# Layer 2's self attention: heads side by side at full width, output made in turned form

## The chip, the core and the metric

One core of a Trainium2 chip. The metric is the device time of one execution in microseconds. TensorE does the matrix products and the turns (transposes), VectorE and ScalarE the elementwise work, GpSimd one small power function per layer norm, and SyncE (SP) issues most of the loads. Each engine runs its own list of instructions in order and waits on semaphores.

## What is computed

The reference is a small network of twelve layers on one tile of 128 tokens by 512 features, with a context of 2048 tokens. Each layer adds its result to x. The change touches the eighth of them, `_L2_attn_ref`, on the layer norm of x:

```python
q = (h @ wq.T).reshape(b, s, 32, 16).transpose(0, 2, 1, 3)
k = (h @ wk.T).reshape(b, s, 8, 16).transpose(0, 2, 1, 3)
v = (h @ wv.T).reshape(b, s, 8, 16).transpose(0, 2, 1, 3)
q = q * cos + _rotate_half(q) * sin
k = k * cos + _rotate_half(k) * sin
k, v = repeat(k, 4, axis=1), repeat(v, 4, axis=1)
scores = einsum('bhqd,bhkd->bhqk', q, k) / sqrt(16)
attn = softmax(where(causal, scores, NEG), axis=-1)
out = einsum('bhqk,bhkd->bhqd', attn, v)
return out.transpose(0, 2, 1, 3).reshape(b, s, 512) @ wo.T
```

The reference also picks blocks of tokens by their scores, but with 128 tokens every token is allowed. There are 32 query heads of 16 features in 8 groups of 4; a group shares one key and one value head. All is float32.

## The kernel before

Everything of one tensor fits one tile: 128 tokens on the partitions. A layer is a class with one method per engine (`sp`, `pe`, `act`, `dve`, `pool`), and the engines' lists are these methods called layer after layer. `Phase` numbers the events: `fill` and `filled` say that a PSUM bank holds a result, `drain`, `drained` and `room` that it has been read and may be written, `mark` and `done` tell of other steps. `Chain.link` (line 96) makes VectorE wait for its own last instruction.

`L2Attn` (lines 2415 to 2583) works like this. SP loads all weights and the rotation tables in one DMA (line 2447). TensorE turns the layer norm (line 239, helper `turn`), projects the queries (8 passes of 512 columns; one float32 product is two passes) and then keys and values (8 passes of 256 columns), both in `project` (line 246). VectorE rotates queries and keys (lines 2542 to 2546). Since a head has only 16 features, TensorE turns each head by itself to 16 partitions (line 2465): four heads in one bank, which ScalarE copies (lines 2520 and 2526). Two such blocks of queries and both of keys are made ahead of the loop.

The loop runs over the 8 groups. Its order on TensorE is written out by hand: scores of group g+1 (four products of a 16-row stationary and 128 columns, line 2482), the turn of the queries of group g+2 (line 2465), one unit of ahead work, then, once the exponential of g is done, the turn of its probabilities, and the product of the turned probabilities of g-1 with the values (stationary 128 x 128, 16 columns, line 2489). VectorE scales and masks (2561), takes the maximum (2564), subtracts it (2565) and sums the exponentials of the group before (2570). ScalarE makes the exponential (2530), copies a query block (2520), copies the turned probabilities (2535) and does its half of the ahead unit (307). Behind the loop the sums are inverted once for all 32 heads (2577), the result of all heads is scaled (2579), turned by TensorE, copied by VectorE (2581) and projected with `wo` (line 246); line 217 adds it to x.

The ahead work (`Ahead`, `k.ahead3`) belongs to layer 3's cross attention. Unit u is 8 passes of 512 or 384 columns on TensorE (line 297), a copy on ScalarE (307) and a store issued from ScalarE's queue (310). Layer 2's self attention hosts units 19 to 27, one ahead of its layer norm and one in each step of the loop; the next layer, `L2Ffn`, hosts unit 28. TensorE may start a unit only when ScalarE has emptied bank 5 of the unit before.

```python
for g in range(GROUPS + 1):
    scores(g + 1); turn16(f"qT{g + 2}", ...)
    k.ahead3.pe(pe, 20 + g)
    pe.wait_ge(*p.done(f"exp{g}"))
    self.turn(pe, k.ps(2 + g % 2), self.probs[g % 2], 4)
    attend(g - 1)
```

(The bounds of the steps and the other waits are left out here.)

Of the kernel before, what the change touches and what calls it, by code (L numbers as in the profile page):

```python
# [177 lines left out]
def heads(ap, h):  # L178
    return ap.rearrange("p (h n) -> p h n", h=h)
# [2235 lines left out]
class L2Attn(Layer):  # L2415
# [1 line left out]

    def __init__(self, k):  # L2420
        super().__init__(k)
        ev = [("load_pack", "load_pack1")] + LN_EVENTS + [("q", "0"), ("kv", "1"), ("v", "v_ready")]
        ev += [(f"kT{j}", "3") for j in range(2)]
        for g in range(GROUPS):
            ev += [(f"qT{g}", "4"), (f"a{g + 1}", "5")]
        for g in range(GROUPS):
            ev += [(f"s{g}", "01"[g % 2]), (f"shift{g}", "shift"), (f"exp{g}", "exp"), (f"pT{g}", "23"[g % 2])]
        self.y = self.p = Phase(k, [("a0", "5")] + ev + [("o", "6"), ("oT", "4"), ("y", "7")])
# [4 lines left out]
        self.wo = pack_[:, C_L2A["wo"]].rearrange("p (o n) -> p o n", o=DC)  # L2433
        self.cos, self.sin = pack_[:, C_L2A["cos"]], pack_[:, C_L2A["sin"]]
        w = k.area("work")
        self.qn, self.tmp, self.kn, self.tmpk, self.v = w[:, 0:512], w[:, 512:1024], w[:, 1024:1152], w[:, 1152:1280], w[:, 1280:1408]
        self.qT, self.kT = w[0:HD2, 1536:5632], w[0:HD2, 5632:6656]
        self.probs = [w[:, 6656:7168], w[:, 7168:7680]]
        self.pT = [w[:, 7680:8192], w[:, 8192:8704]]
        self.on, self.oT = w[:, 8704:9216], w[:, 9216:9728]  # L2440
        self.max, self.sum, self.inv = k.small[:, 0:4], k.small[:, 16:48], k.small[:, 48:80]

    def sp(self, sp):
        k = self.k
        if "L1a" in k.layers:
            sp.wait_ge(*k.layers["L1a"].y.drained("y"))
        sp.dma_start(k.area("pack1", 0, C_L2A["all"]), k.dram["l2a"]).then_inc(self.p.mark("load_pack"), 16)

    def pe(self, pe):
        k, p = self.k, self.p  # L2450
        k.ahead3.pe(pe, 19)
        self.ln_pe(pe, p)
        pe.wait_ge(*p.drained("ln"))
        pe.wait_ge(*p.loaded("load_pack"))
        pe.wait_ge(*p.room("q"))
        self.project(pe, k.ps(0), self.wq, D).then_inc(p.fill("q"), 1)
        pe.wait_ge(*p.room("kv"))
        self.project(pe, k.ps(1), self.wkv, 256).then_inc(p.fill("kv"), 1)
        pe.wait_ge(*p.drained("q"))

        def turn16(name, bank, src, first):
            pe.wait_ge(*p.room(name))
            for j in range(4):
                c = (first + j) * HD2
                last = pe.transpose(k.ps(bank)[0:HD2, j * P:(j + 1) * P], src[:, c:c + HD2], k.ident)
            last.then_inc(p.fill(name), 1)

        for g in range(2):
            turn16(f"qT{g}", 4, self.qn, 4 * g)
        pe.wait_ge(*p.drained("kv"))  # L2470
        for j in range(2):
            turn16(f"kT{j}", 3, self.kn, 4 * j)
        pe.wait_ge(*p.done("v"))
        pe.wait_ge(*p.drained("kT1"))
        pe.wait_ge(*p.room("o"))

        def scores(g):
            pe.wait_ge(*p.drained(f"qT{g}"))
            pe.wait_ge(*p.room(f"s{g}"))
            for h in range(4):  # L2480
                c = 4 * g + h
                last = pe.matmul(k.ps(g % 2)[:, h * P:(h + 1) * P], self.qT[:, c * P:(c + 1) * P], self.kT[:, g * P:(g + 1) * P], start=True, stop=True)
            last.then_inc(p.fill(f"s{g}"), 1)

        def attend(g):
            pe.wait_ge(*p.drained(f"pT{g}"))
            for h in range(4):
                c = 4 * g + h
                last = pe.matmul(k.ps(6)[:, c * HD2:(c + 1) * HD2], self.pT[g % 2][:, h * P:(h + 1) * P], self.v[:, g * HD2:(g + 1) * HD2], start=True, stop=True)
            if g == GROUPS - 1:  # L2490
                last.then_inc(p.fill("o"), 1)

        scores(0)
        for g in range(GROUPS + 1):
            if g + 1 < GROUPS:
                scores(g + 1)
            if g + 2 < GROUPS:
                turn16(f"qT{g + 2}", 4, self.qn, 4 * (g + 2))
            if g < GROUPS:
                k.ahead3.pe(pe, 20 + g)  # L2500
                pe.wait_ge(*p.done(f"exp{g}"))
                pe.wait_ge(*p.room(f"pT{g}"))
                self.turn(pe, k.ps(2 + g % 2), self.probs[g % 2], 4).then_inc(p.fill(f"pT{g}"), 1)
            if g >= 1:
                attend(g - 1)
        pe.wait_ge(*p.drained("o"))
        pe.wait_ge(*p.room("oT"))
        self.turn(pe, k.ps(4), self.on, DC).then_inc(p.fill("oT"), 1)
        pe.wait_ge(*p.drained("oT"))
        pe.wait_ge(*p.room("y"))  # L2510
        self.project(pe, k.ps(7), self.wo, D, src=heads(self.oT, DC)).then_inc(p.fill("y"), 1)

    def act(self, act):
        k, p = self.k, self.p
        k.ahead3.act(act, 19)
        self.ln_act(act, p)

        def queries_T(g):
            act.wait_ge(*p.filled(f"qT{g}"))
            act.activation(self.qT[:, 512 * g:512 * g + 512], k.ps(4)[0:HD2, :], ACT.Copy).then_inc(p.drain(f"qT{g}"), 1)  # L2520

        queries_T(0)
        queries_T(1)
        for j in range(2):
            act.wait_ge(*p.filled(f"kT{j}"))
            act.activation(self.kT[:, 512 * j:512 * j + 512], k.ps(3)[0:HD2, :], ACT.Copy).then_inc(p.drain(f"kT{j}"), 1)
        for g in range(GROUPS + 1):
            if g < GROUPS:
                act.wait_ge(*p.done(f"shift{g}"))
                act.activation(self.probs[g % 2], self.probs[g % 2], ACT.Exp).then_inc(p.mark(f"exp{g}"), 1)  # L2530
            if g + 2 < GROUPS:
                queries_T(g + 2)
            if g >= 1:
                act.wait_ge(*p.filled(f"pT{g - 1}"))
                act.activation(self.pT[(g - 1) % 2], k.ps(2 + (g - 1) % 2), ACT.Copy).then_inc(p.drain(f"pT{g - 1}"), 1)
            if g < GROUPS:
                k.ahead3.act(act, 20 + g)

    def rotate(self, v, src, out, tmp, n):
        both = lambda ap: ap.rearrange("p (h s n) -> p h s n", s=2, n=8)  # L2540
# [5 lines left out]
        return v.tensor_tensor(out, out, tmp, ALU.add)  # L2546

    def dve(self, v):
        k, p = self.k, self.p
        self.ln_dve(v, p)  # L2550
        v.wait_ge(*p.loaded("load_pack"))
        v.wait_ge(*p.filled("q"))
        self.rotate(v, k.ps(0), self.qn, self.tmp, 32).then_inc(p.drain("q"), 1)
        v.wait_ge(*p.filled("kv"))
        v.tensor_copy(self.v, k.ps(1)[:, P:2 * P]).then_inc(p.mark("v"), 1)
        self.rotate(v, k.ps(1)[:, 0:P], self.kn, self.tmpk, 8).then_inc(p.drain("kv"), 1)

        def shift(g):
            pr = heads(self.probs[g % 2], 4)
            v.wait_ge(*p.filled(f"s{g}"))  # L2560
            v.scalar_tensor_tensor(out=pr, in0=heads(k.ps(g % 2), 4), scalar=float(HD2) ** -0.5, in1=every_head(k.causal, 4),
                                   op0=ALU.mult, op1=ALU.add).then_inc(p.drain(f"s{g}"), 1)
            v.wait_ge(*p.drained(f"s{g}"))
            k.link(v.reduce_max(self.max, pr, AX_X))
            v.tensor_tensor(pr, pr, per_head(self.max, P), ALU.subtract).then_inc(p.mark(f"shift{g}"), 1)

        def total(g):

            v.wait_ge(*p.done(f"exp{g}"))
            k.link(v.reduce_sum(self.sum[:, 4 * g:4 * g + 4], heads(self.probs[g % 2], 4), AX_X))  # L2570

        for g in range(GROUPS + 1):
            if g < GROUPS:
                shift(g)
            if g >= 1:
                total(g - 1)
        k.link(v.reciprocal(self.inv, self.sum))
        v.wait_ge(*p.filled("o"))
        v.tensor_tensor(heads(self.on, 32), heads(k.ps(6), 32), per_head(self.inv, HD2), ALU.mult).then_inc(p.drain("o"), 1)
        v.wait_ge(*p.filled("oT"))  # L2580
        v.tensor_copy(self.oT, k.ps(4)).then_inc(p.drain("oT"), 1)
        v.wait_ge(*p.filled("y"))
        self.add_output(v, p)

# [467 lines left out]
```

## Time and profile before

| | us |
|---|---|
| median of 3 runs | 1761.32 (1760.25 to 1762.34) |
| the profiled execution | 1758.48 |
| its span, first to last instruction | 1756.7 |
| TensorE busy | 1676.2 (95%) |
| VectorE busy | 995.3 (57%) |
| ScalarE busy | 447.6 (25%) |
| mean granted TensorE clock | 0.988 |

The profile is one execution; its own time stands beside its span, and the difference of 1.8 us lies around the first and last instruction. A busy TensorE is not one at its peak, because passes overlap and their ends are modelled. A granted clock of 1.00 is 2.4 GHz and one of 0.50 is 1.2 GHz. PE is TensorE's matrix work, PEld its weight loads, DVE VectorE, ACT ScalarE, POOL GpSimd, SPq SyncE's DMA queue. `wide` is banks 0 to 3 of PSUM, `bank` banks 4 to 7, `mem` the one large SBUF tensor.

### The profile page before, as it was taken

Reading aid. Unit: us, or ns where it says so; the run is one execution under the profiler, and the core shown is the slowest. Engines: PE = TensorE matmul, PEld = TensorE weight load, DVE = VectorE, ACT = ScalarE, POOL = GpSimd, SP = SyncE. Lnnn points to the kernel's source line nnn. Section 1 sums busy time; section 2 is a strip of 40 time slices with the busy share of each in tenths; the row PEclk is TensorE's granted clock in tenths of the full one; section 3 lists DMA queues with packets and bytes.
Section 4 is the critical chain, followed back from the end, with each engine's and each line's share of the span. In section 5 each row is a group of like instructions: output and inputs, shape, how many; then the busy total and the mean of one; then the engine's idle time right before and its main releaser. Section 6 shows DMA issues by size and latency. Waiting matters only on the chain.

```text
span 1756.7 us, 22542 instructions
## 1 busy us (share of the span) xinstructions
PE 1676.2 (95%) x8608; PEld 1133.4 (65%) x8608; DVE 995.3 (57%) x1693; ACT 447.6 (25%) x896; POOL 60.3 (3%) x75
## 2 busy tenths in 40 slices
PE   8999889999999999999999999899999999999996
PEld 4455444466767566777677776565667778677774
DVE  2234322358888537667666766443276666766654
ACT  1311111134242311132023213221122333223320
POOL 0000010000000000000000000000100011000100
PEclk9999999999999999999999999999999999999998
DMA  9155640146767251121222213160211211212033
GB/s 352 60 186 169 215 162 1 37 184 266 280 268 281 109 198 43 49 90 43 63 76 66 66 54 114 51 245 23 92 51 52 78 56 52 78 48 91 27 165 139
DMA packets 68826, 205.34 MB, mean 117 GB/s; under 512 B 4120, under 2 KB 52248, under 8 KB 52768
## 3 DMA queue, kind: packets, MB, share of 16 engines
q1 hardware_dynamic: 32800, 186.66, 29.4%
q10 hardware_dynamic: 35968, 17.83, 3.4%
q8 instruction: 45, 0.74, 0.2%
q14 instruction: 13, 0.11, 0.0%
HBM read 188.42 MB, written 16.06 MB: 116 GB/s over the span
## 4 chain that ended last, share of the span: by engine, by line
PE 81%; DVE 10%; ACT 4%; issue 4%; ACTq 1%; POOL 0%; DVEq 0%; POOLq 0%
PE wide L246 13%; PE bank L246 12%; PE wide L2121 12%; PE wide L2180 10%; PE bank L297 7%; PE wide L297 4%; PE wide L1138 4%; PE bank L1190 3%; PE bank L1751 3%; DVE mem L2365 3%; PE bank L239 3%; ACT mem L2286 2%; PE bank L598 1%; PE bank L1170 1%; PE wide L239 1%
## 5 line engine op out<-in xcount | busy, mean ns | idle before, releaser
L246 PE MATMUL bank<-mem 128*128 128x128 f32 (+2 forms) x1576 | 315.2, 356 | 7.2 <-ACT mem L234 5.6
L246 PEld LDWEIGHTS bank<-mem 128*128 128x128 f32 x1576 | 211.3, 194 | 100.3 <-issue 90.3
L246 PE MATMUL wide<-mem 128*128 128x128 f32 (+2 forms) x1360 | 259.9, 344 | 1.7 <-ACT mem L234 1.1
L2180 PE MATMUL wide<-mem 128*128 128x129 f32 x2048 | 247.5, 276 | 6.9 <-ACT mem L2286 6.9
L2180 PEld LDWEIGHTS wide<-mem 128*128 128x128 f32 x2048 | 237.2, 192 | 19.4 <-ACT mem L2286 9.7
L2121 PE MATMUL wide<-mem 128*128 128x512 f32 x512 | 243.3, 600 | 4.3 <-issue 2.4
L246 PEld LDWEIGHTS wide<-mem 128*128 128x128 f32 x1360 | 186.2, 192 | 89.6 <-issue 84.9
L2339 DVE TENSOR_TENSOR mem<-wide,mem 128x512 f32<-128x512 f32 x256 | 176.4, 691 | 115.1 <-PE wide L2121 112.4
L2365 DVE TENSOR_TENSOR mem<-mem 128x2048 f32<-128x2048 f32 (+1 forms) x80 | 144.0, 1858 | 52.0 <-ACT mem L2280 52.0
L297 PE MATMUL bank<-mem 128*128 128x512 f32 (+1 forms) x344 | 148.7, 579 | 3.9 <-issue 3.9
L2121 PEld LDWEIGHTS wide<-mem 128*128 128x128 f32 x512 | 86.8, 190 | 95.3 <-issue 56.8
L2286 ACT ACTIVATE mem<-mem 128x2048 f32<-128x2048 f32 (+1 forms) x80 | 125.5, 1569 | 48.5 <-DVE mem L2365 46.9
L2350 DVE TENSOR_TENSOR mem<-mem 128x1024 f32<-128x1024 f32 x96 | 117.6, 1225 | 3.3
L297 PEld LDWEIGHTS bank<-mem 128*128 128x128 f32 x344 | 66.5, 198 | 71.4 <-issue 61.5
L239 PE MATMUL bank<-mem 128*128 128x128 f32 x464 | 72.8, 278 | 24.4 <-DVE mem L212 8.7
L239 PEld LDWEIGHTS bank<-mem 128*128 128x128 f32 x464 | 55.1, 142 | 58.7 <-issue 31.4
L307 ACT ACTIVATE mem<-wide 128x512 f32<-128x512 f32 (+1 forms) x21 | 12.3, 587 | 292.1 <-PE wide L297 287.0
L1138 PE MATMUL wide<-mem 128*128 128x128 f32 x640 | 73.9, 277 | 0.0
L297 PE MATMUL wide<-mem 128*128 128x512 f32 (+1 forms) x168 | 73.6, 583 | 0.0
L1138 PEld LDWEIGHTS wide<-mem 128*128 128x128 f32 x640 | 73.3, 195 | 0.0
L1310 DVE SCALAR_TENSOR_TENSOR mem<-mem 128x128 f32<-128x128 f32 x240 | 69.4, 347 | 2.0
L307 ACT ACTIVATE mem<-bank 128x512 f32<-128x512 f32 (+1 forms) x43 | 24.2, 562 | 154.7 <-PE bank L297 154.2
(292 smaller groups left out, 1482.1 us busy)
## 6 DMA issues: line engine op xcount, KB each, us to landing
mem<-in_l1a SPq DMA_DIRECT2D x16, 2048.0 KB, 7.4
mem<-in_l1a SPq DMA_DIRECT2D x8, 2560.0 KB, 8.7
mem<-in_l2x SPq DMA_DIRECT2D x16, 1024.0 KB, 5.0
mem<-in_l3x SPq DMA_DIRECT2D x16, 1024.0 KB, 4.9
mem<-in_l0a SPq DMA_DIRECT2D x8, 1536.0 KB, 6.3
mem<-in_l0a SPq DMA_DIRECT2D x8, 1024.0 KB, 5.0
l2x_values<-mem ACTq DMA_DIRECT2D x32, 256.0 KB, 2.4
mem<-scan_cs SPq DMA_DIRECT2D x8, 1024.0 KB, 6.9
```

The source lines that it names most:

```text
L239: last = pe.transpose(out[:, j * P:(j + 1) * P], src[:, j * P:(j + 1) * P], self.k.ident)
L246: last = pe.matmul(out[:, 0:n], src[:, o, :], w[:, o, :], start=start and o == 0, stop=stop and o == DC - 1)
L297: last = pe.matmul(out, k.ctxT[:, o, t * P:(t + 1) * P], self.wv[:, o, 0:n], start=o == 0, stop=o == DC - 1)
L1138: last = pe.matmul(out[:, j * P:(j + 1) * P], self.wx[:, o, t * P:(t + 1) * P], k.xnT[:, o, :], start=o == 0, stop=o == DC - 1)
L1190: last = pe.matmul(k.ps(7), self.yT[:, t * P:(t + 1) * P], self.wout[:, t, :], start=False, stop=stop and t == XT - 1, skip_group_check=True)
L1310: last = v.scalar_tensor_tensor(out=out, in0=src, scalar=w(t, 3 - j), in1=out, op0=ALU.mult, op1=ALU.add)
L2121: pe.matmul(self.k.ps(t % 2), self.keysT[:, t * P:(t + 1) * P], self.qT, start=True, stop=True).then_inc(ph.fill(f"s{t}"), 1)
L2180: last = pe.matmul(k.ps(2 + h // 2)[:, h % 2 * (P + 1):(h % 2 + 1) * (P + 1)], self.probsT[:, c:c + P], self.values[:, t, :], start=t == 0 ...
L2286: act.activation(block, block, ACT.Exp).then_inc(ph.mark(f"exp{j}"), 1)
L2339: v.tensor_tensor(heads(tile(t), PER_GROUP), heads(k.ps(t % 2), PER_GROUP), every_head(self.mask[:, t * P:(t + 1) * P], PER_GROUP), ALU.ad ...
L2350: k.link(v.tensor_tensor(pair, tile(0, 2) if t == 3 else pair, tile(t - 1, 2), ALU.max))
L2365: v.tensor_tensor(block, block, every_head(self.mrow, b - a), ALU.subtract).then_inc(ph.mark(f"shift{j}"), 1)
```

## The change

Heads are put side by side so that the products use all 128 rows.

- The queries are stored as `by_head`: block j (of 4) holds head j of all eight groups, 8 x 16 columns. Four whole turns make them `qT`, in which the partitions are (group, feature).
- The keys are turned once as a whole (partitions: group, feature) and spread: column block g of `spread_keys` holds the keys on the 16 partitions of group g and zeros elsewhere. `own`, a sum over pieces of the identity, is the 0/1 mask for it. One product with 512 moving columns then gives the scores of head j for four groups.
- The values are spread in the same way (`spread_values`, zeroed and filled by eight copies of 16 columns) and are the stationary side, with the turned probabilities as the 128 moving columns; the products of all groups add up in bank 6, which so holds the output in turned form.
- The output is already turned, so the last turn goes, and with it the scaling of the result. The probabilities are normalised instead, in each step: sum, reciprocal and multiply (`norm(i)`), and TensorE's turn waits for `norm(i)` where it waited for the exponential.
- The projections change places (keys and values first), the ahead units stand elsewhere, and the single load becomes ten: queries', keys' and values' weights; the tables; eight for `wo`, whose rows are put in the new order.

There are again 8 steps of four heads (`STEPS = 2 * PER_GROUP`).

```diff
@@ sp
-        sp.dma_start(k.area("pack1", 0, C_L2A["all"]), k.dram["l2a"]).then_inc(self.p.mark("load_pack"), 16)
+        sp.dma_start(k.area("pack1", 0, C_L2A["wkv"].stop), src[:, 0:C_L2A["wkv"].stop]).then_inc(p.mark("load_pack"), 16)
+        sp.dma_start(self.tab, src[:, tab]).then_inc(p.mark("load_tab"), 16)
+        for g in range(GROUPS):
+            rows_ = wo[HALF * (g % 2):HALF * (g % 2 + 1), g // 2, :].rearrange("(j d) n -> d j n", d=HD2)
+            sp.dma_start(self.wo[HD2 * g:HD2 * (g + 1), :, :], rows_).then_inc(p.mark(f"load_wo{g}"), 16)
@@ pe
+        self.project(pe, k.ps(1), self.wkv, 256).then_inc(p.fill("kv"), 1)
...
         self.project(pe, k.ps(0), self.wq, D).then_inc(p.fill("q"), 1)
...
+        self.turn(pe, k.ps(3), self.kn, 1).then_inc(p.fill("kT"), 1)
+        k.ahead3.pe(pe, 20)
...
+        self.turn(pe, k.ps(4), self.by_head, PER_GROUP).then_inc(p.fill("qT"), 1)
+
+        def scores(i):
+            pe.wait_ge(*p.room(f"s{i}"))
+            pe.matmul(k.ps(i % 2), self.qT[:, (i // 2) * P:(i // 2 + 1) * P], self.spread_keys[:, (i % 2) * 512:(i % 2 + 1) * 512],
+                      start=True, stop=True).then_inc(p.fill(f"s{i}"), 1)
+
+        def attend(i):
+            pe.wait_ge(*p.drained(f"pT{i}"))
+            out = k.ps(6)[:, (i // 2) * P:(i // 2 + 1) * P]
             for j in range(4):
+                g = 4 * (i % 2) + j
+                last = pe.matmul(out, self.spread_values[:, g * P:(g + 1) * P], self.pT[i % 2][:, j * P:(j + 1) * P], start=i == 0 and j == 0,
+                                 stop=i == self.STEPS - 1 and j == 3, skip_group_check=True)
+            return last
...
         scores(0)
+        for i in range(self.STEPS):
+            if i + 1 < self.STEPS:
+                scores(i + 1)
+                k.ahead3.pe(pe, 21 + i)
+            pe.wait_ge(*p.done(f"norm{i}"))
+            pe.wait_ge(*p.room(f"pT{i}"))
+            self.turn(pe, k.ps(2 + i % 2), self.probs[i % 2], 4).then_inc(p.fill(f"pT{i}"), 1)
+            if i >= 1:
+                attend(i - 1)
+        attend(self.STEPS - 1).then_inc(p.fill("oT"), 1)
         pe.wait_ge(*p.drained("oT"))
+        pe.wait_ge(*p.loaded(f"load_wo{GROUPS - 1}"))
@@ act
+        act.wait_ge(*p.filled("qT"))
+        act.activation(self.qT, k.ps(4), ACT.Copy).then_inc(p.drain("qT"), 1)
+        k.ahead3.act(act, 20)
+        for i in range(self.STEPS + 1):
...
+                act.activation(self.probs[i % 2], self.probs[i % 2], ACT.Exp).then_inc(p.mark(f"exp{i}"), 1)
...
+                act.activation(self.pT[(i - 1) % 2], k.ps(2 + (i - 1) % 2), ACT.Copy).then_inc(p.drain(f"pT{i - 1}"), 1)
+            if i + 1 < self.STEPS:
+                k.ahead3.act(act, 21 + i)
+        act.wait_ge(*p.filled("oT"))
+        act.activation(self.oT, k.ps(6), ACT.Copy).then_inc(p.drain("oT"), 1)
@@ dve
+        k.link(v.reduce_sum(self.own, heads(k.ident, GROUPS), AX_X))
+        k.link(v.memset(self.spread_values, 0.0))
...
+        for g in range(GROUPS):
+            c = slice(g * HD2, (g + 1) * HD2)
+            last = v.tensor_copy(diagonal[:, g, c], k.ps(1)[:, P:2 * P][:, c])
...
+        v.tensor_tensor(heads(self.spread_keys, GROUPS), every_head(k.ps(3)[:, 0:P], GROUPS), per_head(self.own, P), ALU.mult).then_inc(p.drain("kT"), 1)
...
+        def norm(i):
+
+            pr = heads(self.probs[i % 2], 4)
+            v.wait_ge(*p.done(f"exp{i}"))
+            k.link(v.reduce_sum(self.sum, pr, AX_X))
+            k.link(v.reciprocal(self.inv, self.sum))
+            v.tensor_tensor(pr, pr, per_head(self.inv, P), ALU.mult).then_inc(p.mark(f"norm{i}"), 1)
+
+        for i in range(self.STEPS + 1):
+            if i < self.STEPS:
+                shift(i)
+            if i >= 1:
+                norm(i - 1)
```

`shift(i)` is as before: scale and mask, maximum, subtract.

## Rows read from the trace of the kernel before

**Rows 1.** the page, the chain that ended last, by engine

```profile
PE 81%; DVE 10%; ACT 4%; issue 4%; ACTq 1%; POOL 0%; DVEq 0%; POOLq 0%
```

**Rows 2.** the chain of waits in order of time, one step of the loop (start us, us, what)

```profile
1172.23 1.08 PE wide L2482 x8
1173.31 0.54 PE bank L2465 x4
1173.85 2.58 PE bank L297 x8
1176.43 0.44 PE wide L239 x4
1176.87 0.80 PE bank L2489 x8
```

**Rows 3.** groups of instructions from 1138 to 1211 us: VectorE's scale and mask

```profile
L2561 DVE SCALAR_TENSOR_TENSOR mem<-wide,mem 128x512 f32<-128x512 f32 x8 | 5.5, 691 | 22.2 <-PE wide L2482 22.2
```

**Rows 4.** VectorE in order of time (start us, us, engine, line, tiles)

```profile
1136.78 0.17 DVE L1963 RECIPROCAL mem<-wide 128x2 f32<-128x2 f32 x1 [8.17 <-PE wide L2180]
...
1173.42 0.69 DVE L2561 SCALAR_TENSOR_TENSOR mem<-wide,mem 128x512 f32<-128x512 f32 x1 [2.71 <-PE wide L2482]
...
1174.86 0.69 DVE L2565 TENSOR_TENSOR mem<-mem 128x512 f32<-128x512 f32 x1
1175.47 0.68 DVE L2570 TENSOR_REDUCE mem<-mem 128x4 f32<-128x512 f32 x1
...
1199.54 0.69 DVE L2570 TENSOR_REDUCE mem<-mem 128x4 f32<-128x512 f32 x1 [1.64 <-ACT mem L2530]
1200.26 0.35 DVE L2577 RECIPROCAL mem<-mem 128x32 f32<-128x32 f32 x1
```

**Rows 5.** the chain of waits: runs of passes, and what followed one

```profile
1126.20 10.55 PE wide L2180 x92
...
1147.53 3.71 PE wide L246 x8
...
1151.34 0.42 DVE mem L2542
...
1206.73 5.41 PE bank L246 x8
```

**Rows 6.** the chain of waits around the loop's start; then ScalarE and VectorE at its end

```profile
1152.79 0.70 DVE mem L2546
...
1157.90 2.61 PE wide L2482 x16
...
1161.46 4.89 PE bank L297 x8
...
1197.88 0.49 ACT L307 ACTIVATE mem<-bank 128x384 f32<-128x384 f32 x1 [3.05 <-PE bank L297]
...
1198.81 0.63 ACT L2530 ACTIVATE mem<-mem 128x512 f32<-128x512 f32 x1 [0.44 <-ACT mem L307]
...
1202.72 0.60 ACT L2535 ACTIVATE mem<-wide 128x512 f32<-128x512 f32 x1 [0.44 <-ACT mem L307]
...
1212.17 0.69 DVE L217 TENSOR_TENSOR mem<-bank,mem 128x512 f32<-128x512 f32 x1 [5.49 <-PE bank L246]
```

**Rows 7.** stretches: length, busy us (instructions) of PE, PEld, DVE, ACT, POOL; clock; DMA

```profile
230.70:237.00 6.30, 3.66 (x22) 2.36 (x21) 4.56 (x13) 0.87 (x2) 1.19 (x1) 1.00 0.35 113
...
1159.20:1166.00 6.80, 6.80 (x19) 4.19 (x18) 4.51 (x7) 1.11 (x2) 0.00 (x0) 0.50 1.01 428
...
1203.50:1206.90 3.40, 1.76 (x13) 1.43 (x14) 1.38 (x2) 0.00 (x0) 0.00 (x0) 1.00 0.12 35
...
1217.20:1220.60 3.40, 3.40 (x9) 1.85 (x9) 1.88 (x10) 0.30 (x2) 0.00 (x0) 0.50 0.00 0
```

**Rows 8.** SP's issue of the layer's load; then its size and landing time

```profile
1088.22 0.43 SPq L2447 DMA_DIRECT2D mem<-in_l2a  x1
...
mem<-in_l2a SPq DMA_DIRECT2D x1, 2568.0 KB, 11.1
```

More of the change, by code:

```diff
@@ L2415 @@
 class L2Attn(Layer):
+    STEPS = 2 * PER_GROUP
     def __init__(self, k):
         super().__init__(k)
[L2422 to L2428, printed above, removed]
+        ev = [("load_pack", "load_pack1"), ("load_tab", "load_l2a_rope")] + [(f"load_wo{g}", "load_l2a_out") for g in range(GROUPS)]
+        ev += LN_EVENTS + [("kv", "1"), ("q", "0"), ("v", "v_ready"), ("kT", "3"), ("qT", "4")]
+        for i in range(self.STEPS):
+            ev += [(f"s{i}", "01"[i % 2]), (f"shift{i}", "shift"), (f"exp{i}", "exp"), (f"norm{i}", "norm"), (f"pT{i}", "23"[i % 2])]
+        units = [(f"a{j}", "5") for j in range(GROUPS + 1)]
+        self.y = self.p = Phase(k, units + ev + [("oT", "6"), ("y", "7")])
         for j in range(GROUPS + 1):
@@ L2473, in pe @@
-        pe.wait_ge(*p.done("v"))
[L2474 to L2491, printed above, removed]
@@ L2493, in pe @@
-        scores(0)
[L2494 to L2505, printed above, removed]
@@ L2506, in pe @@
[L2506 to L2508 removed]
+        pe.wait_ge(*p.room("qT"))
+        self.turn(pe, k.ps(4), self.by_head, PER_GROUP).then_inc(p.fill("qT"), 1)
[3 more added lines that the diff above has]
+                      start=True, stop=True).then_inc(p.fill(f"s{i}"), 1)
@@ new lines, in pe @@
+        pe.wait_ge(*p.drained("qT"))
+        pe.wait_ge(*p.done("v"))
+        pe.wait_ge(*p.room("oT"))
+        scores(0)
+        for i in range(self.STEPS):
+            if i + 1 < self.STEPS:
[6 more added lines that the diff above has]
+                attend(i - 1)
@@ L2516, in act @@
         self.ln_act(act, p)
[L2518 to L2537, printed above, removed]
+        act.wait_ge(*p.filled("qT"))
[3 more added lines that the diff above has]
+            if i < self.STEPS:
+                act.wait_ge(*p.done(f"shift{i}"))
+                act.activation(self.probs[i % 2], self.probs[i % 2], ACT.Exp).then_inc(p.mark(f"exp{i}"), 1)
+            if i >= 1:
+                act.wait_ge(*p.filled(f"pT{i - 1}"))
+                act.activation(self.pT[(i - 1) % 2], k.ps(2 + (i - 1) % 2), ACT.Copy).then_inc(p.drain(f"pT{i - 1}"), 1)
[3 more added lines that the diff above has]
+        act.activation(self.oT, k.ps(6), ACT.Copy).then_inc(p.drain("oT"), 1)
     def rotate(self, v, src, out, tmp, n):
@@ L2567, in total @@
[L2567 to L2579, printed above, removed]
@@ new lines, in dve @@
+        last.then_inc(p.mark("v"), 1)
+        self.rotate(v, k.ps(1)[:, 0:P], self.kn, self.tmpk, GROUPS)
+        v.tensor_tensor(self.kn, self.kn, self.tmpk, ALU.add).then_inc(p.drain("kv"), 1)
+        v.wait_ge(*p.filled("q"))
+        self.rotate(v, k.ps(0), self.qn, self.tmp, GROUPS * PER_GROUP)
+        split = lambda ap: ap.rearrange("p (g j d) -> p g j d", g=GROUPS, j=PER_GROUP)
+        turned = self.by_head.rearrange("p (j g d) -> p g j d", g=GROUPS, j=PER_GROUP)
+        v.tensor_tensor(turned, split(self.qn), split(self.tmp), ALU.add).then_inc(p.drain("q"), 1)
@@ new lines, in dve, with shift @@
+        v.wait_ge(*p.filled("kT"))
+        v.tensor_tensor(heads(self.spread_keys, GROUPS), every_head(k.ps(3)[:, 0:P], GROUPS), per_head(self.own, P), ALU.mult).then_inc(p.drain("kT"), 1)
+        def shift(i):
+            pr = heads(self.probs[i % 2], 4)
+            v.wait_ge(*p.filled(f"s{i}"))
+            v.scalar_tensor_tensor(out=pr, in0=heads(k.ps(i % 2), 4), scalar=float(HD2) ** -0.5, in1=every_head(k.causal, 4),
+                                   op0=ALU.mult, op1=ALU.add).then_inc(p.drain(f"s{i}"), 1)
+            v.wait_ge(*p.drained(f"s{i}"))
+            k.link(v.reduce_max(self.max, pr, AX_X))
+            v.tensor_tensor(pr, pr, per_head(self.max, P), ALU.subtract).then_inc(p.mark(f"shift{i}"), 1)
```

54 lines of the change are left out of this document (20 added, 34 removed).

## The prediction, made before the result was known

> **What bounds the kernel now.** The page comes first: the chain that ended last lies on TensorE for 81% of the span, on VectorE for 10% [rows 1]. The share is an average over twelve layers, so what layer 2's self attention is worth is read inside its own stretch, from 1147.5 us, where its projections start, to 1212.17 us, where its output is added. There the chain shows the same step again and again: the scores of a group (1.08), the turn of 16-wide queries (0.54), one unit of ahead work (2.58), the turn of the probabilities (0.44), the product with the values (0.80), together 5.44 us [rows 2]. Nothing but TensorE stands in it: here TensorE is the bound, and VectorE waits 22.2 us over seven steps for the next scores [rows 3]. So a microsecond taken from TensorE in a step counts now, but only until VectorE's own loop becomes longer than TensorE's. That is the question of this change.
>
> **TensorE alone, per step.** Scores were 8 passes (4 products, each float32 product being 2) of 128 columns and 16 rows, 1.08 us; they become 2 passes of 512 columns. A pass of 384 columns takes 2.58 / 8 = 0.32 us [rows 2], so one of 512 takes 0.43 and the scores 0.86. The query turn (0.54) leaves the loop. The value product was 8 passes of 16 columns (0.80) and becomes 8 of 128; 92 passes of 129 columns took 10.55 us, 0.115 each [rows 5], so 0.92. With ahead work and turn as before: 0.86 + 2.58 + 0.44 + 0.92 = 4.80 us, 0.64 less than 5.44. If TensorE stayed the bound, that would be the gain of each step.
>
> **VectorE's new work is put on the path.** Before, TensorE turned the probabilities once the exponential was done; the sums were taken beside that and applied once, at the end. Now the turn waits for `norm(i)`, and VectorE runs `norm(i)` behind `shift(i+1)`, which waits for scores i+1. So each step has a loop through both engines. From the start of scores i+1: scores 0.86; until VectorE sees them 0.22 (at least the 0.11 from the chain's 1172.23 + 1.08 to VectorE's start at 1173.42; after 512-column passes 0.27, as 1147.53 + 0.10 + 8 x 0.43 = 1151.07 against 1151.34; I take a value nearer the second, the kin of the new scores) [rows 2, 4, 5]; scale and mask plus maximum 1.44, subtract 0.61 to the next start; sum 0.72 to the start of the reciprocal; reciprocal 0.20 (a small one took 0.17, and the link behind it is 0.03; the 128x32 one took 0.35, which is the upper end); multiply 0.69, as the 512-column subtract; to TensorE 0.05 [rows 4]. That is 4.79 us to the turn. TensorE has been through with the scores and the ahead work after 0.86 + 2.58 = 3.44, so it stands idle 1.35 us in each step. Then the turn 0.54 (0.44 and 0.10 for the first weights after a wait) and the value product 0.92, and scores i+2 follow: **6.25 us a step against 5.44**. The change makes TensorE's work shorter and the step longer by 0.81. VectorE itself is busy some 3.7 of the 6.25 us, so nothing else queues there; ScalarE's exponential i and copy i-1 are ready a step early.
>
> **The head.** Before, scores 0 start at 1157.90 [rows 6]: four query turns and copies and two of keys stand one behind the other. After: keys and values are projected first, 8 x 0.215 = 1.72 from 1147.63, to 1149.35. VectorE copies eight 16-wide values and rotates the keys while the queries are projected (8 x 0.43, to 1152.79): hidden, as is the zeroing and the sum over the identity before it, by TensorE's turn and ScalarE's copy of the norm; if that cover were gone each would cost at most about 1.4 us (twice a 512-column operation). The key turn is 0.11, ahead work 20 runs to 1155.48. The query rotation takes 2.15 (1151.34 to 1152.79 + 0.70) [rows 5, 6], from 1153.01 to 1155.16, hidden under the ahead work; so is the spreading of the keys, 1024 columns, at most 2 x 0.69, to 1156.55. The query turn ends at 1155.91, ScalarE's copy of 0.60 at 1156.73, scores 0 start at 1156.78: **1.1 us earlier**. Then comes the first wait: scores 0 and 1 end at 1158.60, ahead work at 1161.18, while VectorE does shift 0, shift 1 and norm 0, 2.05 + 2.05 + 1.61 from 1157.96: TensorE waits until 1163.72, 2.5 us. With turn 0, scores 2 start at 1164.26.
>
> Before, this same stretch ran at the lower clock: from 1159.2 to 1166.0 the granted clock is 0.50, 1.2 GHz [rows 7], after five microseconds of 16-row turns and waits; the ahead work that takes 2.58 elsewhere took 4.89 there [rows 6]. I take this stretch to be at 2.4 GHz after the change, since the ahead work now fills those waits. This is where the longer steps are paid for: turn, scores and ahead work were slow, and now nothing is.
>
> **The tail.** Five steps of 6.25 bring scores 7 to 1195.51, turn 6 to 1200.30 and value product 5 to 1201.76. Exponential 7 stands on ScalarE behind ahead unit 27 (copy, DMA issue: 0.93 us from one start to the other [rows 6]), which is filled at 1199.15: the exponential ends at 1200.71, norm 7 (1.61) at 1202.35, turn 7 at 1202.94, value products 6 and 7 at 1204.78. After 0.22 ScalarE's copy (0.60) ends at 1205.60, where the kernel before had VectorE's scaling, a turn and a VectorE copy. The output product starts at 1205.65. Before it took 5.41 us, where the same 8 passes of the query projection took 3.71 [rows 5]: four of its passes fell into a low stretch. I take 3.71 and 0.10 to VectorE: the addition starts at 1209.46 instead of 1212.17 [rows 6].
>
> **The sum: -2.7 us.** By parts: scores 0 1.1 earlier; from there to the output product 48.87 us where it was 48.83, so the seven longer steps use up what the clock and the shorter tail give; the product itself 1.6 shorter. The loads change from one DMA to ten. The one issue took 0.43 us and landed after 11.1, at 1099 [rows 8]; ten of about that issue time are out by 1093, and even if each of the eight small ones took 11.1 alone, one behind the other, all would be there by 1188, ahead of the use at 1205; the queries' part is first. Behind them SP only waits for the end of layer 2's cross attention, so this costs nothing. The profiled execution took 1758.48 us, 2.8 less than the median of 1761.32; I subtract from the median: **1758.6**.
>
> **Open prices.** The reciprocal and the links (0 to +0.15 a step, +1), visibility after a product (0.11 to 0.27, from -0.8 to +0.4 over all), the output product at the low clock (+1.7). Low stretches are as long as those seen, 3.4 or 6.8 us [rows 7], and each full one costs 1.7 us of TensorE's work (5.41 against 3.71).
>
> **Rivals.**
> 1. *The next layer keeps the full clock.* The stretch 1217.2 to 1220.6, at 0.50 [rows 7], lies behind the layer norm of the next layer. All of that moves by 2.7 us, and whether the fall meets it again is a matter of where it lands. If it does not, another 1.7 is gained: -4.4, 1756.9. For it: such a stretch does not come after every layer norm (none at 1147). Chance 0.26.
> 2. *The first wait brings the clock down.* 2.5 us of waiting near 1161 to 1163.7 are about as empty as 1203.5 to 1206.9, where TensorE was busy 1.76 of 3.4 us before the clock fell [rows 7]. One low stretch then doubles turn 0 and scores 2 (+1.4) and the rest hides: -1.3, 1760.0. Chance 0.18.
> 3. *Slower: the wait in every step brings the clock down.* If each of the steps 1 to 6 had one low stretch behind its wait of 1.35, turn, value product and scores, all on the path, would lose 1.7 a step: 10.2 - 2.7 = +7.5, 1768.8. It ends above +0.2% from four such stretches on (6.8 - 2.7 = 4.1). Against it: from 230.7 to 237.0 TensorE was busy 3.66 of 6.3 us, with the clock at 1.00 [rows 7], less than the 4.9 of 6.25 here. Chance 0.06. The Trainium skill ("TensorE: Matmul & The Clock Gate", A second HAM failure mode: psum-queue depth-cycling) speaks for it: frequent micro-idles between groups of matmuls make the clock oscillate. By that rule the change is slower; the row at 230.7 does not bear it out.
> 4. *TensorE stays the bound.* Were `norm` ready under the ahead work, a step would be 4.8 and five steps give 5 x 1.45 more: -10, 1751.4. The code's order speaks against it. Chance 0.04.
> 5. *The normal path costs more than counted*, 0.2 to 0.3 a step over eight steps: -0.7, 1760.6. Chance 0.10.
>
> The forecast itself, -2.7, has 0.36. From -2.7 with rival 1 on one side and 2, 5 and the scatter of the runs shown (2 us) on the other, the range is 1755.3 to 1762.3. Faster or slower by over 0.2% means 3.5 us, about what a measurement can tell. Faster: most of rival 1 (0.22), rival 4 (0.04), and 0.15 of the forecast and others by their scatter: 0.41. Slower: rival 3 and a tail, 0.06. The rest, 0.53, within it.
>
> **What would show it.** A step of 6.25 us between starts of scores, with TensorE idle 1.3 to 1.4 before the turn and the releaser VectorE's normalising multiply; a first wait of 2.5; scores 0 1.1 us earlier; clock 1.00 from 1159 to 1166 and in the output product; the output product beginning near 1205.7. Wrong would be a step near 4.8 (the loop through VectorE not binding), a step over 7 with clock 0.50 in it, a wait for `load_l2a_out`, or the layer ending within 0.5 us of 1212.

## The result and the profile after

The changed kernel takes 1755.91 us (median of 8 runs, 1754.0 to 1760.62) where the kernel before takes 1761.44 (8 runs, 1758.9 to 1764.51). The ratio is 0.9973, with a 95% interval of 0.9960 to 0.9985: 4.8 us less, between 2.6 and 7.0 (the two medians alone are 5.5 apart). A second set of the same kernel gave a median of 1755.23 and a ratio of 0.996 (0.9947 to 0.9973). The forecast was 1758.6, 2.7 us less.

The two profiles tell less by their spans than by this layer. The profiled execution of the changed kernel was its longest (1760.62 us, span 1758.8), because the seven layers ahead took 1148.41 us instead of 1143.82. Their code is the same. The ten loads of the change are issued within them, but do not explain it: nine edited versions of the changed kernel with the same ten loads, below, reach this layer after 1141.9 to 1145.2 us. So the measure of this study is the layer itself: from its first norm instruction (line 208) to that of the next layer. In the timeline after, of VectorE:

```profile
1148.41 0.69 DVE L208 BATCH_NORM_STATS2 mem<-mem 128x6 f32<-128x512 f32 x1
...
1214.26 0.69 DVE L208 BATCH_NORM_STATS2 mem<-mem 128x6 f32<-128x512 f32 x1
```

That is 65.85 us. Before, the same instruction stood at 1143.82 and at the row here:

```profile
1212.89 0.69 DVE L208 BATCH_NORM_STATS2 mem<-mem 128x6 f32<-128x512 f32 x1
```

which is 69.07 us. The layer is 3.2 us shorter, and the next layer takes 36.0 in both.

One step of the changed loop, in the chain of waits in order of time (start us, us, what); it answers to [rows 2]:

```profile
1179.77 0.66 PE wide L239 x4
1180.43 0.89 PE bank L2485 x8
1181.32 0.88 PE wide L2477 x2
1182.22 0.70 DVE mem L2561
1182.95 0.70 DVE mem L2564
1183.67 0.69 DVE mem L2565
1184.36 0.61 DVE mem L2571
1184.99 0.19 DVE mem L2572
1185.20 0.70 DVE mem L2573
1185.95 0.66 PE wide L239 x4
```

This is one of the steps from the second on. Before, the chain stayed on TensorE; now it crosses to VectorE after the scores (line 2477) and comes back to the turn (line 239). From turn to turn are 6.18 us; between the first two turns, which have no value product (line 2485) between them, are 5.28. The ahead work (line 297) is not in it any more: it runs beside VectorE. The groups of instructions of the stretch show the same wait from both sides; the first answers to [rows 3]:

```profile
L2561 DVE SCALAR_TENSOR_TENSOR mem<-wide,mem 128x512 f32<-128x512 f32 x8 | 5.5, 691 | 15.8 <-PE wide L2477 15.8
...
L239 PE MATMUL wide<-mem 128*128 128x128 f32 x33 | 5.5, 286 | 10.1 <-DVE mem L2573 10.1
```

VectorE still waits for scores, and TensorE now waits 10.1 us in all for line 2573, the normalising multiply: 2.38 at the first turn, 1.18 to 1.19 in six steps, 0.58 at the last.

The places where the layer begins and ends, again in the chain; they answer to [rows 5, 6]:

```profile
1152.11 5.44 PE wide L246 x16
...
1161.40 1.11 PE wide L2477 x2
...
1168.32 0.66 PE wide L239 x4
...
1206.61 0.66 PE wide L239 x4
...
1209.80 3.71 PE bank L246 x8
...
1213.54 0.70 DVE mem L217
```

Everything is 4.58 us later than before, as 1152.11 against 1147.53 shows. Taken off that: scores 0 start at 1156.82 (forecast 1156.78), turn 0 at 1163.74 (1163.72), turn 7 at 1202.03 (1202.40), the output product at 1205.22 (1205.65), the addition at 1208.96 (1209.46; before 1212.17). Stretches of the same profile, with the granted clock third from the end, as in [rows 7]:

```profile
1157.60:1161.40 3.80, 3.07 (x13) 1.75 (x12) 3.22 (x6) 0.69 (x2) 0.00 (x0) 1.00 1.03 418
1163.80:1170.60 6.80, 4.42 (x16) 2.40 (x15) 4.98 (x10) 2.35 (x4) 0.00 (x0) 1.00 1.01 418
1170.60:1207.00 36.40, 28.70 (x132) 18.03 (x131) 22.08 (x38) 10.21 (x18) 0.00 (x0) 1.00 0.26 88
1209.80:1213.50 3.70, 3.70 (x9) 1.79 (x10) 0.00 (x0) 0.00 (x0) 0.00 (x0) 1.00 0.00 0
1218.80:1222.20 3.40, 3.40 (x7) 1.68 (x7) 1.90 (x10) 0.30 (x2) 0.00 (x0) 0.50 0.00 0
```

From the head through the loop to the output product the clock is 2.4 GHz. The low stretch in the next layer is there as before.

### The profile page after: what moved, and what is told of

Its sections match the earlier page's. It is cut to its first block, busy times and chain, and to the rows that moved or that the text cites. A ratio compares the mean times of both kernels' runs of the same rounds, so it can differ in the third digit from the quotient of the medians.

```text
span 1758.8 us, 22355 instructions
## 1 busy us (share of the span) xinstructions
PE 1670.9 (95%) x8521; PEld 1125.4 (64%) x8521; DVE 1003.6 (57%) x1716; ACT 444.0 (25%) x888; POOL 59.9 (3%) x75
## 4 chain that ended last, share of the span: by engine, by line
PE 79%; DVE 11%; ACT 4%; issue 4%; DMA 1%; ACTq 1%; POOL 0%; DVEq 0%; POOLq 0%
PE wide L246 13%; PE bank L246 12%; PE wide L2121 12%; PE wide L2180 10%; PE bank L297 6%; PE wide L297 4%; PE wide L1138 4%; PE bank L1190 3%; PE bank L1751 3%; DVE mem L2365 3%; PE bank L239 3%; ACT mem L2286 2%; PE wide L239 1%; PE bank L1170 1%; PE bank L598 1%
## 5 line engine op out<-in xcount | busy, mean ns | idle before, releaser
L239 PEld LDWEIGHTS bank<-mem 128*128 128x128 f32 x464 | 55.5, 143 | 58.2 <-issue 31.6
```

The source lines that it names most:

```text
L239: last = pe.transpose(out[:, j * P:(j + 1) * P], src[:, j * P:(j + 1) * P], self.k.ident)
```

## The experiments

All are the changed kernel or the kernel before with small edits. "Layer" is the measure above, from one profile each; the ratio is that of whole runs to the kernel before, run beside each set. By the two measures the gains differ by up to 3.8 us, in both directions, so what a small edit does is read from the layer, and a layer is one profile.

| kernel | layer us | median us | ratio (95%) |
|---|---|---|---|
| before, two profiles | 69.07, 69.07 | 1761.4 | 1 |
| changed, two profiles | 65.85, 65.84 | 1755.9, 1755.2 | 0.9973, 0.9960 |
| a_swap | 62.29 | 1753.0 | 0.9947 (0.9930 to 0.9964) |
| a_three | 57.97 | 1748.8 | 0.9927 (0.9911 to 0.9942) |
| a_more | 68.22 | 1763.2 | 1.0008 (0.9997 to 1.0019) |
| a_nonorm | 58.64 | 1750.0 | 0.9943 (0.9924 to 0.9961) |
| b_head | 68.50 | 1764.5 | 1.0016 (1.0001 to 1.0032) |
| a_nohead, two profiles | 67.88, 68.84 | 1760.0 | 0.9991 (0.9977 to 1.0005) |
| a_best | 61.33 | 1752.2 | 0.9946 (0.9928 to 0.9965) |
| a_exp | 55.82 | 1747.1 | 0.9932 (0.9913 to 0.9951) |
| a_spread | 54.96 | 1747.7 | 0.9934 (0.9913 to 0.9954) |

### Is the step a loop through both engines?

**a_swap.** Only the place of the scores changes.

```diff
-                scores(i + 1)
                 k.ahead3.pe(pe, 21 + i)
...
             self.turn(pe, k.ps(2 + i % 2), self.probs[i % 2], 4).then_inc(p.fill(f"pT{i}"), 1)
+            if i + 2 < self.STEPS:
+                scores(i + 2)
             if i >= 1:
                 attend(i - 1)
```

> The changed kernel with one thing in another place: the scores of step i+2 are issued right behind the turn of step i, ahead of the value product of step i-1, which then runs beside VectorE. Theory (each step is a loop through both engines): the value product, 0.9 us, leaves the loop, so the step falls from 6.18 to about 5.3 us; over five steps 4.4 us, of which about 0.9 comes back at the end because ahead unit 27 and so the last exponential come later: 3.6 us less than the changed kernel, 6.8 less than the kernel before. Rival (TensorE's own work sets the step and the clock explains the rest): nothing moves, since TensorE does the same work, within 0.3 us.

The layer took 62.29 us, 3.56 less than the changed kernel, with the same instructions. In the chain, the scores now stand right behind the turn, and the next turn comes 5.28 us later:

```profile
1179.68 0.66 PE wide L239 x4
1180.34 0.87 PE wide L2477 x2
...
1184.96 0.66 PE wide L239 x4
```

The value product left the loop, as the first theory says; had TensorE's own work set the step, nothing could have moved.

**a_more.** One VectorE copy of 512 columns more in `norm`, to a tile that nobody reads.

```diff
             k.link(v.reciprocal(self.inv, self.sum))
+            v.tensor_copy(self.k.area("work", 7168, 7680), pr)
             v.tensor_tensor(pr, pr, per_head(self.inv, P), ALU.mult).then_inc(p.mark(f"norm{i}"), 1)
```

> The changed kernel with one more 512-column copy on VectorE ahead of each normalising multiply, to a tile that nobody reads. Theory: norm is on the path of every step, so each step grows by 0.6 to 0.7 us, 6.18 to 6.8 or 6.9, and the layer by eight times that, about 5.2 us. Rival (VectorE has room, since it is busy 3.7 of 6.2 us): no more than 0.7 us over the layer.

The layer grew by 2.37 us, under half of what was expected and over three times the rival's. VectorE's timeline tells why:

```profile
1176.33 0.18 DVE L2572 RECIPROCAL mem<-mem 128x4 f32<-128x4 f32 x1
1176.54 0.43 DVE L2573 COPY mem<-mem 128x512 f32<-128x512 f32 x1
...
1176.88 0.69 DVE L2574 TENSOR_TENSOR mem<-mem 128x512 f32<-128x512 f32 x1
```

The copy costs 0.34 us to the start of the multiply, not 0.6 to 0.7: from SBUF to SBUF this float32 copy took 0.43 where the two-operand operation took 0.69. The step is 6.51 (scale and mask at 1173.56 and 1180.07) where it was 6.18: all of the added time is on the path. The mechanism held; the price of a copy was taken from the wrong kind of row.

**a_nonorm.** The reciprocal and the multiply are left out, so the probabilities are not divided by their sum, and the turn waits for the exponential.

```diff
-            pe.wait_ge(*p.done(f"norm{i}"))
+            pe.wait_ge(*p.done(f"exp{i}"))
...
-            k.link(v.reciprocal(self.inv, self.sum))
-            v.tensor_tensor(pr, pr, per_head(self.inv, P), ALU.mult).then_inc(p.mark(f"norm{i}"), 1)
```

> The changed kernel without the reciprocal and the normalising multiply; the turn of the probabilities waits for the exponential, as before the change, and the division of the probabilities by their sum is left out. Theory: the first wait goes (2.5 us), each step is TensorE's 4.8 us (1.37 less, over some six steps), 11 us less in the layer: 65.9 to about 54.8. Rival (the steps are long for another reason, such as the products over 128 rows): the step stays at 6.2.

The step fell to 4.77 us (0.44, 0.89, 0.86 and 2.58), so the products over 128 rows are not what makes it long. But the layer took 58.6, not 54.8. The chain shows the missing four microseconds:

```profile
1155.68 11.60 DMA l3x_values<-mem
...
1168.00 4.51 PE bank L297 x8
...
1173.84 0.86 PE wide L2477 x2
1174.70 2.58 PE bank L297 x8
```

ScalarE's part of ahead unit 22 could not start, because its staging buffer was still being stored, until 11.60 us after the issue. TensorE waited 2.03 us for it; and the eight passes behind that wait, 2.58 us elsewhere, took 4.51, because TensorE's clock fell right behind the wait (0.50 from 1168.3 to 1171.7). The late store is met again below.

### Can the longer step be had back?

**a_three.** A third buffer for the probabilities, and scores two steps ahead.

```diff
-        self.probs = [w[:, 5120:5632], w[:, 5632:6144]]
+        self.probs = [w[:, 5120:5632], w[:, 5632:6144], w[:, 6144:6656]]
...
         scores(0)
+        scores(1)
         for i in range(self.STEPS):
+            if i + 2 < self.STEPS:
+                scores(i + 2)
             if i + 1 < self.STEPS:
-                scores(i + 1)
                 k.ahead3.pe(pe, 21 + i)
```

> The changed kernel with three buffers for the probabilities in place of two, and the scores issued two steps ahead of their use, so that VectorE has the whole step for shift and norm. Theory: VectorE's 3.7 us are hidden behind TensorE's 0.86 + 2.58 + 0.44 + 0.92 = 4.8, the step is 4.8 us and the wait before each turn is gone; from turn 0 to turn 6 about 27 us instead of 36, of which some 1.3 comes back at the last exponential: 7.7 us less than the changed kernel, 10.9 less than before. Rival (VectorE or ScalarE is the bound, or the products at full width run slower than 0.115 us a pass): the step stays above 5.5 us. Rival (the busier TensorE changes nothing because the clock falls elsewhere): a stretch at 0.50 inside the loop.

The layer took 57.97 us where 58.2 was expected, and the chain of a step is on TensorE alone again:

```profile
1174.05 0.89 PE bank L2485 x8
1174.94 0.86 PE wide L2477 x2
1175.80 2.58 PE bank L297 x8
1178.38 0.44 PE wide L239 x4
1178.82 0.89 PE bank L2485 x8
```

0.89 + 0.86 + 2.58 + 0.44 = 4.77 us, against the 4.80 that the prediction gave for TensorE alone. This version is 12.9 us faster than the kernel before (10.2 to 15.7).

**a_best.** On top of it, unit 22 is moved into the first wait, and the exponential is issued ahead of ScalarE's part of the unit.

```diff
+        k.ahead3.pe(pe, 21)
         for i in range(self.STEPS):
             if i + 2 < self.STEPS:
                 scores(i + 2)
-            if i + 1 < self.STEPS:
-                k.ahead3.pe(pe, 21 + i)
+                k.ahead3.pe(pe, 22 + i)
```

(and the same shift of the units on ScalarE, where the exponentials move as shown for a_exp below)

> The kernel with three buffers and scores two steps ahead, with ahead unit 22 moved from the last step into the first wait (so units 23 to 27 too move one step up) and each exponential issued ahead of ScalarE's part of the ahead unit. Theory: the first wait of 1.3 to 2.4 us is filled, and at the end the last exponential no longer stands behind ahead unit 27, so that turn 7 follows turn 6 after about 1.7 us instead of 3.5; the first turn comes 0.9 later. Sum: 2.2 us less in the layer than the kernel with three buffers (58.0 to 55.8), 13 less than before. Rival (the step is now bound by VectorE, or the fall of the clock in the next layer takes it back): no difference from the kernel with three buffers within 0.5 us.

Neither: the layer took 61.33 us, 3.4 more than a_three. In the chain:

```profile
1157.68 11.64 DMA l3x_values<-mem
...
1170.04 5.46 PE bank L297 x8
```

A store of 192 KB, issued at 1157.68 (unit 20), landed 11.64 us later. Before that time eight loads of 1 MB each for the next layer's experts, and two of 1.25 MB together for the layer after it, had been issued on SP's queue; the DMA engines moved 414 to 416 GB/s from 1148 to 1170. Unit 22 uses unit 20's buffer. Moved up by one step it ran into that store: TensorE waited 3.35 us for ScalarE, and its clock was at 0.50 from 1168.9 to 1175.6, so the eight passes of line 297 took 5.46 us. ScalarE's wait is in the changed kernel too, 3.81 us, where nobody waits for ScalarE; from the timeline after, the issue of unit 20's store and the copy of unit 22:

```profile
1161.71 0.37 ACTq L310 DMA_DIRECT2D l3x_values<-mem  x1
...
1173.42 0.49 ACT L307 ACTIVATE mem<-bank 128x384 f32<-128x384 f32 x1 [3.81 <-DMA l3x_values<-mem]
```

It falls in with what the Trainium skill says ("DMA: Bandwidth & Descriptors", Issuing engines are not separate DMA queues): transfers started by different engines run on the same 16 DMA engines and interleave. The store left from ScalarE's queue and the loads from SP's, and it took 11.64 us beside them.

**a_exp.** a_three with the change on ScalarE alone, the units where they were.

```diff
+        exp(0)
         for i in range(self.STEPS + 1):
-            if i < self.STEPS:
-                act.wait_ge(*p.done(f"shift{i}"))
-                act.activation(self.probs[i % 3], self.probs[i % 3], ACT.Exp).then_inc(p.mark(f"exp{i}"), 1)
+            if i + 1 < self.STEPS:
+                exp(i + 1)
             if i >= 1:
...
             if i + 1 < self.STEPS:
                 k.ahead3.act(act, 21 + i)
```

> The kernel with three buffers, ahead units where they were, and on ScalarE each exponential issued ahead of its part of the ahead unit. Theory: the last exponential no longer waits for unit 27, turn 7 follows turn 6 after 1.3 us instead of 3.5, and the layer takes 2.1 us less than 58.0, about 55.9; the unit that waited for a late store stays off the path. Rival (the copy of the turned probabilities, now behind the next exponential, comes late): the step grows over 4.8 us.

The layer took 55.82 us, as expected (about 55.9). At the end of the chain the last two turns (line 239) stand 1.33 apart, with one value product between them:

```profile
1189.20 0.44 PE wide L239 x4
1189.63 0.89 PE bank L2485 x8
1190.53 0.44 PE wide L239 x4
```

**a_spread.** a_best, with the loads of the next layer's experts handed out one at a turn; the two loads for layer 3 stand behind them in SP's list and so come later too.

```diff
         for j in range(self.SLOTS):
+            sp.wait_ge(*k.layers["L2a"].y.filled(f"pT{j}"))
             self.load_expert(sp, j)
```

> The kernel with ahead unit 22 in the first wait, which took 61.3 us, with one thing changed in the next layer: SP issues the load of expert j only after turn j of this layer, instead of all eight at once ahead of it. Theory (the store of unit 20 lands 11.6 us late because 8 MB of experts are ahead of it on the DMA engines, and unit 22 waits for its buffer): the stores land within 5 us, ScalarE waits for none, and the layer takes 55.8 us. Rival (the store is slow by itself, or the queue of ScalarE is): ScalarE's wait of 5.9 us stays and the layer takes 61 us.

The layer took 54.96 us where a_best took 61.33. Unit 20's store now landed after 2.0 us, and line 307 waited for TensorE only; its issue, with size and landing time, and then the wait:

```profile
l3x_values<-mem ACTq DMA_DIRECT2D x1, 192.0 KB, 2.0
...
ACT mem L307 <- PE bank L297: 21.6, 8, 6.4
```

So the loads were the cause of the late store. The other stores did not all land within 5 us, though: the median was 5.6 and the longest 11.9, only no longer where a buffer was wanted. The layer came out 0.8 us below the 55.8 expected. By whole runs a_exp and a_spread can't be told apart, nor from a_three: their intervals lie over one another. All three beat both kernels.

### What keeps the clock up in the head?

**b_head.** The kernel before, with the ahead unit of the head alone.

```diff
         self.project(pe, k.ps(1), self.wkv, 256)
+        k.ahead3.pe(pe, 20)
         pe.wait_ge(*p.drained("q"))
```

(and units 21 to 27 one step earlier, on both engines)

> The kernel before with one part of the change alone: ahead unit 20 is moved from the loop to the place behind the projections, where it fills TensorE's waits, and the units 21 to 27 move one step up. Theory of the clock: the stretch at 1.2 GHz behind the head goes away, scores and ahead work there run at full speed, and the loop has one unit less: 3 to 3.5 us less than the kernel before, as much as the whole change brings, with no product at full width. Rival (the low stretch stays because turns and products of 16 rows keep the engine as good as idle): 0 to 1 us less. Rival (the head only grows by the unit's 2.6 us, which the loop gives back): no difference.

The layer took 68.50 us, 0.6 less; whole runs took 2.8 us more (0.2 to 5.6). The low stretch did not go, it shrank to 3.3 us, and the one at the layer's end grew to 6.8:

```profile
1161.20:1164.50 3.30, 3.30 (x7) 1.79 (x6) 3.13 (x5) 1.11 (x2) 0.00 (x0) 0.50 1.01 417
1202.10:1208.90 6.80, 6.02 (x10) 2.53 (x9) 0.69 (x1) 0.00 (x0) 0.00 (x0) 0.50 0.00 0
```

But this version does not fill the waits that matter. The unit covers the rotation of the queries; behind it TensorE still waits for ScalarE's copies between the 16-row turns (1.17, 0.72 and 0.72 us). In the last 4.9 us ahead of the first scores, first in the kernel before, then in b_head, TensorE was busy for the same share:

```profile
1153.00:1157.90 4.90, 2.25 (x16) 1.22 (x17) 1.50 (x7) 2.24 (x4) 0.00 (x0) 1.00 1.02 419
```

```profile
1153.60:1158.45 4.85, 2.24 (x17) 1.21 (x16) 0.00 (x0) 2.73 (x5) 0.00 (x0) 1.00 1.02 420
```

So b_head cannot tell whether products of 16 rows or these waits keep the low stretch.

**a_nohead and a_nohead2.** The reverse: the changed kernel with unit 20 back in the loop, profiled twice.

```diff
-        k.ahead3.pe(pe, 20)
         pe.wait_ge(*p.drained("q"))
...
-                k.ahead3.pe(pe, 21 + i)
+            k.ahead3.pe(pe, 20 + i)
```

> The changed kernel with ahead unit 20 put back into the loop, where the kernel before had it, so that nothing fills TensorE's waits between the projections and the first scores, and the units 21 to 27 one step later. Theory of the clock: a stretch at 1.2 GHz comes back behind the head, as in the kernel before, though no product has 16 rows any more; with the unit that now stands in the last step (about 1.9 us more on the path than the wait it fills) the layer takes 2.3 to 3.7 us more than the changed kernel's 65.9. Rival (16-row turns and products made the clock fall, not the waits): no low stretch near the head, and 1.9 us more.

> The changed kernel with ahead unit 20 in the loop once more, to see whether the head keeps the clock in a second execution. Theory (products of 16 rows made the clock fall in the kernel before): no stretch at 0.50 between 10 and 25 us after the layer's start, layer 67.9 us. Rival (the first of these profiles was only placed luckily): a low stretch there and a layer of 68.5 to 71.

The first profile has no low stretch there (67.88 us, of which 2.03 more than the changed kernel by the unit in the last step), the second has one (68.84). The same place in each, first a_nohead, then a_nohead2:

```profile
1153.60:1157.00 3.40, 0.66 (x4) 0.42 (x5) 3.08 (x6) 0.60 (x1) 0.00 (x0) 1.00 1.02 416
1157.00:1161.00 4.00, 3.98 (x11) 2.19 (x12) 2.74 (x5) 0.63 (x1) 0.00 (x0) 1.00 1.02 427
```

```profile
1151.50:1154.00 2.50, 0.66 (x4) 0.42 (x4) 2.47 (x5) 0.04 (x1) 0.00 (x0) 1.00 1.03 417
1154.20:1157.50 3.30, 2.84 (x4) 1.32 (x5) 0.87 (x3) 0.36 (x1) 0.00 (x0) 0.50 1.03 427
```

**b_again and a_again.** Both kernels as they are.

> The kernel before once more, for a second profile. Theory: a stretch at 0.50 behind the 16-row turns again, a loop at 5.44 us a step, a layer of 67.4 to 71 us; the stretches ahead of this layer may differ. Rival (the low stretch of the first profile was chance): a head at full clock and a layer near 66.

> The changed kernel once more, as it is. Theory: the layer takes 65.9 us again (69.1 before), whatever the layers ahead of it do, and the time is 3 to 5 us less than before. If the low stretch of the next layer can be missed, this run or another of this set shows the next layer 1.7 us shorter than 36.0.

The layer took 69.07 us and 65.84 us. The second profile of the kernel before has both low stretches again:

```profile
1158.40:1165.20 6.80, 6.80 (x19) 4.17 (x18) 4.52 (x7) 1.11 (x2) 0.00 (x0) 0.50 1.02 429
1206.20:1209.50 3.30, 3.30 (x5) 1.24 (x5) 0.00 (x0) 0.00 (x0) 0.00 (x0) 0.50 0.00 0
```

and in that of the changed kernel there is none in the layer. The next layer took 34.3 us in both, with its low stretch missing in both, where it had been there in both first profiles.

Of the head this much is shown. The clock was low there for 6.8 us in both profiles of the kernel before, for 3.3 in b_head, for 0 and 3.3 in the two of a_nohead, and not at all in the nine profiles with whole turns and unit 20 in the head. Waits alone can bring it down: a_nohead has no product of 16 rows. Whether turns and products of 16 rows or columns take part stays open, because each version that has them in the head has the waits between them as well. In the loop of the kernel before they come without waits, 1.62 of each 5.44 us, and there the clock stayed at 2.4 GHz (1.00 from 1166.0 to 1203.4).

At the layer's end it is the same: the output product met the low clock in all three profiles with the old loop (before, b_again, b_head), and in none of the eleven with the new one. No version changes the end alone.

## Why the prediction was right, and where it was not

**The loop through both engines** held, and is shown: a_swap took the value product out of it, a_more lengthened it by all that was added, a_nonorm and a_three dissolved it. The step was 6.18 us, not 6.25, and TensorE's wait in it 1.19, not 1.35. The term that was too large is the time to VectorE's view of the scores: 0.86 + 0.22 = 1.08 were counted, 0.90 passed (1181.32 to 1182.22). The turn with its start took 0.66 in the chain where 0.54 was counted, the value product 0.89 for 0.92. So two errors, -0.18 and +0.12, partly cancel.

**The head** came out within 0.05 us: scores 0 at 1156.82 for 1156.78, turn 0 at 1163.74 for 1163.72. Its clock was full, as said. The reason given, that the ahead work fills the waits, is only part of it: b_head has the ahead work there and keeps a low stretch of 3.3 us. What the change also takes away are the 16-row turns with the waits for their copies, one whole turn and one copy in their place. The prediction counted that as time and not for the clock, and no run tells which of the two, turns or waits, did it.

**The tail** held: turn 7 stood 2.13 us behind turn 6 (2.10 counted), and the output product took 3.71. For that last number the prediction gave no reason: it took the product at full clock, 1.6 of its 2.7 us, and priced the low clock at +1.7. That it came so in all eleven profiles of the new loop is more than the prediction argued. The addition came 0.50 earlier than forecast, of which 0.37 stands already at turn 7, after the shorter steps. So the layer's term was -3.2 where -2.7 was forecast.

**Ten loads for one** cost nothing: no wait for them is in the chain.

**"ScalarE's exponential and copy are ready a step early"** overlooked a wait of 3.81 us for a store. It cost nothing here, but two versions ran into it, and the expectations of a_nonorm and a_best missed for that reason.

**The rivals.** That the waits bring the clock down in every step is not seen: 1.00 from 1170.6 to 1207.0, with TensorE busy 28.7 of 36.4 us. The rule of the Trainium skill on micro-idles ("TensorE: Matmul & The Clock Gate", A second HAM failure mode) did not show here. The first wait, 2.38 us, did not bring it down either, though a wait of 2.03 in a_nonorm and one of 3.35 in a_best did. The next layer's low stretch comes or not with either kernel, in one profile of two each, so these profiles show no gain by it. The step was neither 4.8 (the fourth rival) nor over 6.25 (the fifth).

**What stays open.** The time of 1755.91 lies near the lower end of the range (1755.3 to 1762.3), and the second set's median, 1755.23, just below it. Whole runs say -4.8 (2.6 to 7.0) and, in the second set, -7.0 (4.8 to 9.3) us; the layer in the profiles accounts for 3.2. The second interval leaves that out, so by it at least 1.6 us of the unprofiled runs were not forecast and are not located. That the whole time came within the range is in part luck.

The clock may be where it went. In the second set the granted clock of whole runs is 0.9866 on average for the kernel before (17 runs) and 0.9914 for the changed one (5). By estimate, 0.0048 of 1757 us is 8.4 us of full speed; the layer's own low stretches, 6.8 and 3.4 us at half speed, make 5.1 of that, which leaves 3.3 for other layers. The profiled executions do not show it: 0.988 and 0.989 before, 0.989 twice after. The layers ahead took 1141.9 to 1148.4 us in the profiles of this study with the same code, a larger scatter than that; in which of them runs without a profile differ was not tried.

## What to carry to other kernels

Before moving work onto an engine that is "busy half the time", follow one step of the loop through every engine: here VectorE had room, but its new work stood between two steps of TensorE, and a lighter TensorE gave a longer step. One more buffer, with the first product issued a step earlier, gave 7.9 us in the layer, where the change had brought 3.2. And when a faster version moves a transfer up, look what else is in the DMA queues then.

## What the hardware showed

A product over 16 rows is not cheaper than one over 128 here: 0.135 us a pass in the kernel before (1.08 / 8) against 0.11 after (0.89 / 8), both with 128 moving columns. A turn of 16 columns took 0.135 (0.54 / 4), a whole one 0.11 (0.44 / 4). The value product with 16 moving columns took 0.10 a pass (0.80 / 8), hardly less than the 0.11 with 128. A store of 192 KB issued from ScalarE's queue while 8 MB of loads ran landed after 11.6 us; without those loads it landed after 2.0 (a_spread).
